# One more wait on GpSimd: the last weights' low parts are made after the second attention's queries are split

## The chip, the cores and the metric

The program runs on 8 cores of one Trainium2 chip, one batch element per core, with no exchange between the cores. The time is device microseconds of the slowest core. The median of three runs of the kernel before is 195.33 us (195.15 to 195.89).

## What is computed

Each core has 256 tokens of width 256 and a context of 256 rows. Four blocks add to the tokens: attention with projections, a mixture of 8 experts with capacity 64, attention without projections (causal), and a mixture in which every token takes its two best of 8 output matrices, beside a shared one. The change lies between the second block and the fourth:

```
x = x + tanh(g_xattn[0]) * L0_attention(layernorm(x), ctx, mask)
x = x + tanh(g_ffn[0])   * L0_experts(layernorm(x))
x = x + tanh(g_xattn[1]) * L1_attention(q=layernorm(x), k=v=ctx, causal)   # 16 heads of 16
x = x + tanh(g_ffn[1])   * L1_ffn(layernorm(x)):
      hid = swiglu(fx @ w1_shared);   shared = swiglu(fx @ w_shared_in) @ w_shared_out
      out = shared + sum_e wdense[:, e] * (hid @ w2[e])
```

## The kernel before

Each engine has its own program, written out by hand in order; semaphores are the only link between them, and nothing is moved by a scheduler. An engine that waits holds up all that stands behind the wait in its program. 128 partitions hold tokens (two tiles of 128) or features.

**Queries of an attention.** `norm(2, ...)` on VectorE (L547) writes the normed tokens to `q32`, one instruction for each token tile. `parts(dve, chain, 1, "q", ...)` (L254 to L262) then splits the float32 queries into three bfloat16 parts, so that the products of the parts give float32 accuracy: a cast (hi), a subtraction (rest `rq`), a cast of the rest (mid), a subtraction (lo). It does so in two halves of 8 heads. The lo part of each half raises `q_lo`. ScalarE (L427, L430) copies the same parts to their other places in `q_nat` and raises `q_copied`. TensorE (`turn_q`, L783) turns `q_nat` with 32 transposes: the first 16 wait for half 0 (`q_lo` at 1), the other 16 for half 1 (`q_lo` at 2).

**The attention.** For each of 4 groups of 4 heads TensorE makes scores (L813, L815), VectorE takes the maximum of each row straight out of PSUM (L569, L570; two instructions a head), and `minus_maximum` writes the negated maxima of a group as two bfloat16 parts: `hi` (L578, reads `mx` in SBUF, writes `mparts` in SBUF) and `lo` (L579, reads `mx` and `mparts`, both in SBUF). TensorE turns these (L825) and adds them to the scores through a matmul (L842); ScalarE takes the exponential (L457); TensorE multiplies by the values (L858). The order on TensorE is the list ORDER: the scores for the maxima of five heads stand ahead of the first L825, and four more heads' ahead of each further one, with the other group's score matmuls between them. TensorE waits at L825 for `lo`; VectorE takes the next group's maxima after that.

**The last weights.** The last block's weights are split into a high part, copied by ScalarE as float32r (L513, raises `w_hi`), and a low part, raw minus high, subtracted by GpSimd (L408, raises `w_lo`). There are seven pieces: six of 128x1024 and one of 128x512. On GpSimd they stand behind `rstd(2)` (the factor of the norm ahead of the second attention) and ahead of `rstd(3)` (the one behind that attention). TensorE waits for all seven ahead of the last block's products (L1078).

TensorE has small matmuls on zeros (`keep_warm`, L770) in places where it would wait: three after each step of a norm and of the query split, one after each of the first heads.

Of the kernel before, what the change touches and what calls it, by code (L numbers as in the profile page):

```python
# [100 lines left out]
def build_program(nc, x, ctxT, ctx, mask, g_xattn, g_ffn, wq, wk, wv, bq, bk, bv, gate0, gate_up, down,  # L101
                  ws_in, w1s, ws_out, w2, wg1, gbias, out):
    with ExitStack() as keep:
        def sem(name):
            return keep.enter_context(nc.semaphore(name))
# [113 lines left out]
        A = [{n: sem(f"{n}_{layer}") for n in NAMES} for layer in range(2)]  # L219
# [30 lines left out]
        def parts(eng, chain, layer, what, src, rest, nat, places, cuts):  # L250

            a = A[layer]
            hi, _, mid, _, lo = places
            made = [chain.add(eng.tensor_copy(part(nat, hi, cuts[0]), src[:, cuts[0]]))]  # L254
            for i, heads in enumerate(cuts):
                eng.wait_ge(chain.sem, made[i])
                eng.tensor_tensor(rest[:, heads], src[:, heads], part(nat, hi, heads), ALU.subtract).then_inc(a[what + "_r"], 1)
                if i + 1 < len(cuts):
                    made.append(chain.add(eng.tensor_copy(part(nat, hi, cuts[i + 1]), src[:, cuts[i + 1]])))
                eng.wait_ge(a[what + "_r"], i + 1)  # L260
                chain.then(eng.tensor_copy(part(nat, mid, heads), rest[:, heads]))
                eng.tensor_tensor(part(nat, lo, heads), rest[:, heads], part(nat, mid, heads), ALU.subtract).then_inc(a[what + "_lo"], 1)  # L262
# [59 lines left out]
        def _(pool):  # L322
# [12 lines left out]
            def rstd(i, factor=1.0):  # L335

                pool.wait_ge(mv_ok[i], TT)
                chain.then(pool.tensor_scalar(rs[i][:, 0, :], mv[i][:, :, 1], EPS, factor, ALU.add, ALU.mult))  # L338
                pool.tensor_tensor(rs[i][:, 1, :], rs[i][:, 0, :], half[:], ALU.pow).then_inc(rs_ok[i], 1)
# [64 lines left out]
            for i, (raw, part_of) in enumerate(PIECES):  # L404
                pool.wait_ge(w_hi, i + 1)
                if i == 0:
                    pool.wait_ge(up_ps, CHUNKS - 2)
                pool.tensor_tensor(part_of[LO], raw, part_of[HI], ALU.subtract).then_inc(w_lo, 1)  # L408
            rstd(3)

# [2 lines left out]
        def _(act):  # L413
# [8 lines left out]
            def copies(layer, what, src, rest, nat, places, cuts):  # L422

                a = A[layer]
                _, (first, last), _, second, _ = places
                for i, heads in enumerate(cuts):
                    act.activation(rows_of(nat, heads)[:, :, first:last, :], reps(src, heads, last - first), ACT.Copy)\  # L427
                       .then_inc(a[what + "_copied"], 1)
                    act.wait_ge(a[what + "_r"], i + 1)
                    act.activation(part(nat, second, heads), rest[:, heads], ACT.Copy).then_inc(a[what + "_copied"], 1)  # L430
# [740 lines left out]
```

## Time and profile before

The page is of core 2, the slowest of 8 cores.

| | |
|---|---|
| median of three runs | 195.33 us |
| the profiled execution, first to last instruction (span) | 194.4 us |
| spans of the 8 cores | 191.3 to 194.4 us |
| PE busy | 165.3 us (85%) x1127 |
| DVE busy | 101.1 us (52%) x247 |
| ACT busy | 63.8 us (33%) x102 |
| POOL busy | 37.7 us (19%) x57 |
| chain that ended last | PE 61%, DVE 25%, DMA 4%, POOL 3%, ACT 2% |
| DMA | mean 159 GB/s over the span |

PE is TensorE, DVE is VectorE, ACT is ScalarE, POOL is GpSimd. The span is what one execution took from its first to its last instruction on this core; it is the only time that the page has of that execution. The shares of the chain say on which engine the end of the program depended for how long. A busy time does not say that the engine worked all the while: a duration counts from the start of an instruction to its end.

### The profile page before, as it was taken

To read this page: it belongs to the slowest core of one execution; us is meant where nothing else is said; L and a number is where in the kernel's file an instruction comes from. 1 tells how busy PE (TensorE), PEld (TensorE's weight loads), DVE (VectorE), ACT (ScalarE), POOL (GpSimd) and SP (SyncE) were. 2 spreads that over 40 slices of the span, in tenths; PEclk is the share of its full clock that TensorE was granted. 3 is DMA by queue.
4 is the path that set the end of the run, shared out by engine and by line. 5 is a ranking of instruction groups with operands and counts; after the bars stand their busy time and mean duration, and the time that the engine had idled before them with its cause. 6 is when DMAs were issued, how large, how long until landed. Compare 5 with 4: busy or idle time off the path is not lost.

```text
span 194.4 us, 2878 instructions; the slowest of 8 cores (191.3 to 194.4 us)
## 1 busy us (share of the span) xinstructions
PE 165.3 (85%) x1127; PEld 99.1 (51%) x1127; DVE 101.1 (52%) x247; ACT 63.8 (33%) x102; POOL 37.7 (19%) x57
## 2 busy tenths in 40 slices
PE   6787799997698999999999997533399998899993
PEld 2566646652474344444534454100377864399883
DVE  0459898736498021011210212799949746455654
ACT  2045726671470042220222049411053561243000
POOL 2189940001000400000000000799500000100000
PEclk9979789999979999999999999965559999998888
DMA  5699999999300089999999993000000000000000
GB/s 129 161 241 308 351 330 356 330 325 334 142 3 0 2 236 283 295 330 364 300 351 319 339 340 145 0 0 0 0 0 2 3 0 3 0 0 3 0 27 27
DMA packets 5341, 31.01 MB, mean 159 GB/s; under 512 B 1360, under 2 KB 2000, under 8 KB 3152
## 3 DMA queue, kind: packets, MB, share of 16 engines
q1 hardware_dynamic: 5328, 30.83, 49.1%
q8 instruction: 9, 0.15, 0.3%
q14 instruction: 4, 0.03, 0.1%
HBM read 30.56 MB, written 0.26 MB: 159 GB/s over the span
## 4 chain that ended last, share of the span: by engine, by line
PE 61%; DVE 25%; DMA 4%; POOL 3%; ACT 2%; issue 2%; SPq 1%; POOLq 0%; DVEq 0%; ACTq 0%
PE ps L999 14%; PE ps L1078 10%; PE ps L1023 7%; DMA maski<-in_mask 4%; PE ps L858 3%; PE ps L840 3%; PE ps L783 3%; PE ps L842 3%; DVE q L547 2%; PE ps L1010 2%; PE ps L770 2%; PE ps L1030 2%; DVE q_nat L254 2%; PE ps L976 2%; DVE mx L567 2%
## 5 line engine op out<-in xcount | busy, mean ns | idle before, releaser
L770 PE MATMUL ps<-zerosb 128*128 128x512 bf16 x87 | 27.6, 429 | 11.5 <-DVE q L547 4.0
L999 PE MATMUL ps<-gu_s,k_t 128*64 128x512 f32 x128 | 30.5, 600 | 0.0
L457 ACT ACTIVATE probs<-ps 128x512 f32<-128x512 f32 (+1 forms) x32 | 17.3, 544 | 18.6 <-PE ps L844 10.1
L695 DVE TENSOR_TENSOR probs<-probs,ps 128x512 f32<-128x512 f32 x8 | 5.5, 688 | 34.2 <-PE ps L999 32.7
L338 POOL TENSOR_SCALAR rs<-mv 128x2 f32<-128x2 f32 x4 | 0.8, 193 | 110.0 <-DVE mv L542 110.0
L770 PEld LDWEIGHTS ps<-zerosb 128*128 128x128 bf16 x87 | 8.0, 106 | 24.0 <-DVE q L547 4.5
L840 PE MATMUL ps<-q_t,k_t 99*128 99x256 bf16 (+1 forms) x64 | 15.8, 260 | 0.1
L492 ACT ACTIVATE probs<-ps 128x512 f32<-128x512 f32 x8 | 4.8, 598 | 32.0 <-PE ps L999 32.0
L1023 PE MATMUL ps<-wd_s,probs 128*64 128x256 f32 x128 | 15.2, 381 | 0.0
L842 PE MATMUL ps<-mT,head_row 128*128 128x256 bf16 x64 | 15.0, 260 | 0.0
L999 PEld LDWEIGHTS ps<-gu_s,k_t 128*64 128x64 f32 x128 | 8.3, 136 | 12.4 <-issue 11.7
L1023 PEld LDWEIGHTS ps<-wd_s,probs 128*64 128x64 f32 x128 | 8.9, 137 | 6.7 <-issue 3.1
L783 PE MATMUL ps<-identb,q_nat 128*99 128x128 bf16 (+1 forms) x64 | 6.3, 283 | 7.0 <-DVE q_nat L262 4.7
L408 POOL TENSOR_TENSOR w_lo<-w_s,w_hi 128x1024 fp32r<-128x1024 f32 x5 | 11.8, 2378 | 0.0
L567 DVE TENSOR_REDUCE mx<-ps 128x2 f32<-128x512 f32 x16 | 10.6, 686 | 1.5 <-PE ps L810 1.3
L783 PEld LDWEIGHTS ps<-identb,q_nat 128*99 128x99 bf16 (+1 forms) x64 | 5.8, 176 | 8.4 <-issue 5.6
L756 DVE SCALAR_TENSOR_TENSOR xn<-ps,wd,xn 128x256 f32<-128x256 f32 x14 | 6.8, 484 | 3.2 <-PE ps L1078 2.8
L858 PE MATMUL ps<-probs,v_aug 128*32 128x256 f32 (+1 forms) x128 | 7.7, 358 | 0.4 <-ACT probs L457 0.3
L840 PEld LDWEIGHTS ps<-q_t,k_t 99*128 99x128 bf16 (+1 forms) x64 | 6.2, 97 | 3.2 <-ACT probs L457 1.8
L813 PE MATMUL ps<-k_t,q_t 96*128 96x128 bf16 (+1 forms) x32 | 6.9, 270 | 0.1
L1078 PE MATMUL ps<-w_hi,hid_hi 128*128 128x512 f32 x16 | 6.9, 433 | 0.0
L1078 PE MATMUL ps<-w_hi,hid_lo 128*128 128x512 f32 x16 | 6.9, 433 | 0.0
(207 smaller groups left out, 309.3 us busy)
## 6 DMA issues: line engine op xcount, KB each, us to landing
gu_s<-in_gate_up SPq DMA_DIRECT2D x8, 2048.0 KB, 17.7
wd_s<-in_down SPq DMA_DIRECT2D x8, 1024.0 KB, 18.4
w_s<-in_w SPq DMA_DIRECT2D x1, 2048.0 KB, 13.3
wsi_s<-in_ws_in SPq DMA_DIRECT2D x1, 512.0 KB, 9.4
w_s<-in_w1s SPq DMA_DIRECT2D x1, 512.0 KB, 10.1
ctxT_s<-in_ctxT SPq DMA_DIRECT2D x1, 256.0 KB, 3.1
wk_s<-in_wk SPq DMA_DIRECT2D x1, 256.0 KB, 3.4
xs<-in_x SPq DMA_DIRECT2D x1, 256.0 KB, 4.7
```

The lines of the kernel that those rows point to most:

```text
L408: pool.tensor_tensor(part_of[LO], raw, part_of[HI], ALU.subtract).then_inc(w_lo, 1)
L457: act.activation(probs[g % 2][:, h, 0:width], bank(SCORE_K[h % 2])[:, 0:width], ACT.Exp).then_inc(a["p_ok"], 1)
L567: dve.tensor_reduce(mx[:, :, n], b.rearrange("p (t k) -> p t k", t=TT), AX, ALU.max).then_inc(a["mx_ok"], 1)
L770: pe.matmul(bank(b).rearrange("p (a b) -> p a b", a=4), zerosb[:], bcast(zerosb[:], 1, 4), start=True, stop=True, skip_group_check=True)
L783: last = pe.transpose(bank16(b)[0:rows, hh * S + t * P:hh * S + (t + 1) * P], nat[:, GH * g + hh, t, 0:rows], identb[:])
L813: pe.matmul(b[:, t * P:t * P + (t + 1) * P], q, kt[0:rows, n, 0:(t + 1) * P], start=True, stop=False, skip_group_check=True)
L840: pe.matmul(to, kt[0:rows, n, t * P:(t + 1) * P], q_t[0:rows, n, lo:S], start=True, stop=False, skip_group_check=True)
L842: last = pe.matmul(to, head_row[:, h, :], mT[:, g, lo:S], start=False, stop=layer == 0, skip_group_check=True)
L858: last = pe.matmul(bank(VALUES[g % 2])[32 * hh:32 * hh + 32, lo:S], v_aug[layer][:, t, GH * g + hh, :], probs[g % 2][:, hh, t * S:t * S + ...
L999: last = pe.matmul(bank(banks[j % 2])[64 * e:64 * e + 64, :], xin[:, d, 2 * pair + e, :], gu_s[j % GU_SLOTS][:, w, e, d, :], start=(d == 0 ...
L1023: last = pe.matmul(bank(DOWN)[64 * e:64 * e + 64, 0:D], hT_s[:, j % 2, i, 64 * e:64 * e + 64], wd_s[j % WD_SLOTS][:, e, i, :], start=(c == ...
L1078: last = pe.matmul(dst, stationary(a, k), moving(b, k), start=(k == 0 and i == 0), stop=(k == inner - 1 and i == len(PART_PRODUCTS) - 1))
```

## The change

Ahead of the first of its seven subtractions, GpSimd now waits for one semaphore more: that VectorE has written the lo parts of both halves of the second attention's queries.

```diff
             for i, (raw, part_of) in enumerate(PIECES):
                 pool.wait_ge(w_hi, i + 1)
                 if i == 0:
                     pool.wait_ge(up_ps, CHUNKS - 2)
+                    pool.wait_ge(A[1]["q_lo"], 2)
                 pool.tensor_tensor(part_of[LO], raw, part_of[HI], ALU.subtract).then_inc(w_lo, 1)
             rstd(3)
```

No instruction is added, removed or reordered on any engine.

## Rows read from the trace of the kernel before

**Rows 1.** Chain that ended last: start us, us, engine, output, line, count.
```profile
123.56 4.78 DVE q L547 x2
128.36 2.33 DVE q_nat L254
...
137.90 1.37 DVE q_nat L262
139.41 3.62 PE ps L783 x32
...
171.39 19.29 PE ps L1078 x102
```

**Rows 2.** Timeline of POOL, 123 to 139: start, us, engine, line, operation, shapes [idle before].
```profile
123.49 9.39 POOL L408 TENSOR_TENSOR w_lo<-w_s,w_hi 128x1024 fp32r<-128x1024 f32 x4
132.84 2.53 POOL L408 TENSOR_TENSOR wsi_lo<-wsi_s,wsi_hi 128x1024 fp32r<-128x1024 f32 x1
135.33 2.38 POOL L408 TENSOR_TENSOR w_lo<-w_s,w_hi 128x1024 fp32r<-128x1024 f32 x1
137.68 1.30 POOL L408 TENSOR_TENSOR wso_lo<-wso_s,wso_hi 128x512 fp32r<-128x512 f32 x1
```

**Rows 3.** Timeline of DVE: another norm, and the query split's last three instructions.
```profile
48.08 0.73 DVE L547 TENSOR_SCALAR xn<-xs,mv,rs 128x256 f32<-128x256 f32 x2 [1.13 <-POOL rs L339]
...
139.19 0.41 DVE L257 TENSOR_TENSOR rq<-q,q_nat 128x256 f32<-128x256 f32 x1
139.63 0.30 DVE L261 CAST q_nat<-rq 128x256 bf16<-128x256 f32 x1
139.97 0.43 DVE L262 TENSOR_TENSOR q_nat<-rq,q_nat 128x256 bf16<-128x256 f32 x1
```

**Rows 4.** Windows: stretch, length, busy by engine (count), granted TensorE clock, DMA.
```profile
128.00:139.00 11.00, 2.93 (x6) 0.57 (x6) 10.90 (x6) 1.59 (x3) 10.98 (x6) 0.50 0.00 0
139.00:145.00 6.00, 5.59 (x46) 5.09 (x47) 3.17 (x9) 3.27 (x4) 0.00 (x0) 0.50 0.00 0
145.00:150.00 5.00, 4.75 (x52) 3.37 (x51) 4.64 (x19) 1.13 (x3) 0.00 (x0) 1.00 0.00 0
```

**Rows 5.** Timeline of PE around the wait for the normed queries.
```profile
123.58 0.82 PE L770 MATMUL ps<-zerosb 128*128 128x512 bf16 x3 [0.24 <-POOL rs L339]
128.39 1.46 PE L770 MATMUL ps<-zerosb 128*128 128x512 bf16 x3 [3.98 <-DVE q L547]
```

**Rows 6.** Timeline of DVE, second attention: first maxima, and `minus_maximum` of three groups.
```profile
143.60 0.29 DVE L569 TENSOR_REDUCE mx<-ps 128x1 f32<-128x128 f32 x1 [2.41 <-PE ps L815]
...
144.14 0.29 DVE L569 TENSOR_REDUCE mx<-ps 128x1 f32<-128x128 f32 x1
...
146.28 0.17 DVE L578 TENSOR_SCALAR mparts<-mx 128x8 bf16<-128x8 f32 x1
146.49 0.17 DVE L579 SCALAR_TENSOR_TENSOR mparts<-mx,mparts 128x8 bf16<-128x8 f32 x1
...
149.31 0.17 DVE L578 TENSOR_SCALAR mparts<-mx 128x8 bf16<-128x8 f32 x1
...
152.58 0.17 DVE L578 TENSOR_SCALAR mparts<-mx 128x8 bf16<-128x8 f32 x1
```

**Rows 7.** Timelines of DVE and of POOL, first attention, 23 to 27.
```profile
23.87 2.73 DVE L567 TENSOR_REDUCE mx<-ps 128x2 f32<-128x512 f32 x4 [0.64 <-PE ps L810]
...
23.53 1.15 POOL L257 TENSOR_TENSOR rk<-ctx_s,k_nat 128x512 f32<-128x512 f32 x1
...
25.47 1.15 POOL L262 TENSOR_TENSOR k_nat<-rk,k_nat 128x512 bf16<-128x512 f32 x1
```

**Rows 8.** Timelines of DVE and of POOL, 10 to 13.
```profile
10.50 0.69 DVE L257 TENSOR_TENSOR rk<-k,k_nat 128x512 f32<-128x512 f32 x1
...
10.60 0.65 POOL L354 TENSOR_SCALAR maskr<-maskr 128x2 f32<-128x2 f32 x1
...
12.77 0.20 POOL L358 TENSOR_TENSOR maskp<-maskr,maskp 128x2 bf16<-128x2 f32 x1
```

## The prediction

> **What bounds the kernel now.** I read the chain of waits first, from the end of the expert block on. It passes through the norm and the query split on VectorE, without a break from 123.56 to 139.41, and then goes to TensorE's transposes [rows 1]. These are seven instructions (two norms, five of the split's first half) on 128x256 elements, so I looked for what the same forms cost elsewhere. Two norms took 0.73 us near 48, and the second half of the same split ran at 0.41, 0.30 and 0.43 us [rows 3], against 2.3 to 2.4 us each in the chain. The reader is to see one shape at two prices. GpSimd's timeline has the reason: its subtractions fill 123.49 to 138.98 without a gap, at 2.35 us each [rows 2], VectorE makes one instruction for each of GpSimd's, and the price falls back as soon as the last ends. So GpSimd's low parts hold the chain here, though nothing waits for their result: TensorE uses them only at 171.39 [rows 1], 32 us after they are done. The windows show a second cost: the granted clock is 0.50 from 128 to 145, and 1.00 from 145 [rows 4].
>
> **What the change removes.** Nothing is added but a wait. GpSimd starts when VectorE ends the split, and so the seven instructions run alone:
> - norms 0.73 plus a gap of some 0.04;
> - the first half: cast 0.30, subtraction 0.41, cast 0.30, cast 0.30, subtraction 0.43 [rows 3], and four gaps of 0.04: 1.9 us.
> This ends half 0 at 123.56 + 0.77 + 1.9 = 126.25, where before it was 137.90 + 1.37 = 139.27: **13.0 us** earlier. Half 1 takes 1.21 us as before (139.19 to 140.40) and ends at 127.5.
>
> **The clock.** Before, TensorE ended its small matmuls at 124.40 and had nothing until 128.39 [rows 5]; the clock was at 0.50 after that gap and came back at 145, 5.6 us into steady work [rows 4]. That 0.50 is 1.2 GHz, and 1.00 is 2.4 GHz. Now the gap is gone: norm, first subtraction and half 0 come within 2.7 us, with three matmuls after each of the first two. I take the full clock at the start of the attention. Before, 4.34 us lay from the end of half 0 to the first maximum (139.26 to 143.60), nearly all TensorE at half clock: 3.62 for the transposes [rows 1]. At full clock these need 1.8, of which half must wait for half 1, 1.25 us behind half 0; with the first scores that makes 2.5 us, so 1.8 saved. The four heads' maxima took 2.68 to the first `hi` at 146.28; when scores are ahead, a head takes 0.54 (143.60 to 144.14), so 2.2: 0.5 saved [rows 6]. Together **2.3 us**, between 0 (clock stays low) and 2.3. The first `hi` is then due at 126.25 + 2.5 + 2.2 = 131.0, **15.3 us** earlier.
>
> **What the change adds.** GpSimd's 15.5 us now run from 127.6 to 143.2, beside the attention's maxima. Ends by the old pitches [rows 2]: 129.95, 132.3, 134.65, 137.0, 139.5, 141.9, 143.2. Which of VectorE's instructions there do they hold?
> - Maxima, and the copies out of PSUM. Four maxima of the first attention took 2.73 us, 0.68 each, while GpSimd made three instructions from SBUF to SBUF [rows 7]. I cost these at nothing.
> - `hi` and `lo` go from SBUF to SBUF. No row has them beside a GpSimd instruction. The nearest is the mirror image: GpSimd's own operations on two elements took 0.65 beside VectorE's 0.69 us subtraction, but 0.20 beside nothing [rows 8]. So an operation of two elements waits for the whole of a long one of the other engine. Bounds: nothing (below nothing has no mechanism, since less waiting than none isn't possible), or each of the pair waits for the end of a GpSimd instruction. I take the upper bound, to which the row is nearest.
>
> The Trainium skill has a rule that speaks against this change ("SBUF — State Buffer", section "SBUF: two separate sides"): GpSimd and a VectorE instruction that has two SBUF inputs, or runs in a 2-port mode, share one pair of ports, and whoever starts first keeps it for the whole instruction. `lo` has two SBUF inputs and would be held for certain; the maxima read PSUM and would not. By the rule the sum comes out with the stalls worked out below, without it with none; the durations of rows 2 and 3, and rows 7, agree with it.
>
> The stalls, at full clock. `hi` of group 0 is ready at 131.0, waits to 132.3, and `lo` behind it, whose data come 0.2 us later, misses that gap and waits to 134.65: done 134.8, not 131.4: 3.4 us. Behind a `lo` the next `hi` follows after 2.65 (146.66 to 149.31 [rows 6]): 137.45. It waits to 139.5, its `lo` to 141.9, done 142.05, not 137.85: 4.2 us. Group 2 comes 2.9 us later, at 144.95, and GpSimd is done. **7.6 us** of stalls. With the shorter instructions that GpSimd may have when VectorE takes no turns (1.15 us for 512 elements [rows 7], so 2.1 to 2.3) it is some 6. Both stalls are on the path: TensorE waits at L825 for `lo`, VectorE's next maxima stand behind `lo`.
>
> Queued behind GpSimd's new wait are its seven subtractions and the last norm's factor. The subtractions end at 143, the products need them at about 163, the factor is needed at about 158: 15 us of cover.
>
> Sum: 15.3 - 7.6 = 7.7 off the span of 194.4: 186.7. TensorE now idles 3 to 4 us at each of the two stalls, as long as the idle behind which the clock was at 0.50 before. At half clock group 1's work (2.65 us, TensorE without a pause) takes 5.3: its `hi` comes at 140.1, waits to 141.9, `lo` to 143.2, done 143.35, 1.3 us later; group 2, still slow, can add up to 2.9. So 0, or 1.3 to 4.2; I take 0.7, since the clock may hold. That makes a span of 187.4. The median of the runs is 0.9 above the profiled span, so **188.3 us**.
>
> **Rivals.**
> 1. Only `lo` is held (`hi` has one SBUF input of 8 elements). `lo` waits to 132.3, then to 137.0, then to 141.9: 1.05 + 1.65 + 1.65 = 4.3 us. Span 194.4 - 15.3 + 4.3 = 183.4, time 184.3. For it: `hi` is of another kind than rows 8's partner; against it: casts and norms with one SBUF input were held too [rows 1].
> 2. Neither is held, being too short to matter: span 179.1, time 180.0. Against it rows 8.
> 3. The stalls let the clock fall for good and phases are unlucky: a third group is held (up to 4.2 us more), or the slow clock lasts into the part where TensorE works without pause. 4 to 5 us over the forecast's sum: 191 to 193.5.
> 4. Slower: every VectorE instruction that writes to SBUF is held, the maxima too. Then VectorE makes one instruction for each of GpSimd's, as before: 7 in 15.5 us, which take some 2 us alone, so 13.5 us are lost, and the clock is lost again (2.3), with 1 to 2 more in the stretch after. 13.0 - 13.5 - 1.5: span 196.4, time 197.3. It decides from the point where stalls pass the 13.0 us. Against it stand four maxima at full speed [rows 7].
> 5. The change does nothing: VectorE's slowness had another cause, as ScalarE reading the same `q32`. ScalarE was busy 1.59 of 11 us [rows 4], so it holds little. Time 195.3.
>
> **Chances.** Forecast 0.52 (own range 185.8 to 191.0), rival 1 0.18, rival 2 0.10, rival 3 0.13, rival 4 0.04, rival 5 0.03. A measurement of this kernel can tell about 0.5% (1 us) from no change. Faster than 194.3 come the first four, 0.93; within it rival 5 and a bit of 4, 0.03; slower 0.04. The range runs from 182.0, which leaves rival 2 out, to 192.0, which leaves out the upper half of rival 3 and what is behind it.
>
> **What would show it.** The two norms near 0.4 us each and the split at 0.3 to 0.43; GpSimd's first subtraction right behind the second L262. A clock of 1.00 when the transposes start. L578 and L579 at 1 to 2.5 us in two groups and at 0.17 in the others, L569 and L570 unchanged at 0.29 and 0.41. TensorE idle ahead of L825. I am wrong if L578 or L579 stay at 0.17 beside GpSimd's subtractions, if the maxima grow, or if the clock falls between the stalls for more than 5 us.

## The result and the profile after

| | before | after |
|---|---|---|
| median of the runs | 195.25 us (195.15 to 195.89, 4 runs) | 189.07 us (188.84 to 190.77, 4 runs) |
| ratio, 95% interval | | 0.970 (0.965 to 0.975) |
| span of the profiled execution, slowest core | 194.4 us (core 2) | 187.1 us (core 0) |
| spans of the 8 cores | 191.3 to 194.4 | 184.3 to 187.1 |
| DVE busy | 101.1 us | 92.6 us |

The change saves 6.2 us, 3%. The forecast was 188.3 us, with a span of 187.4. In some executions the cores of one die show a lower granted clock than the others and the whole takes longer (193.6 us in one of four of e1_tiny, where the other three took 180.3 to 181.2), and the times of the experiments below leave such executions out.

The page after is of core 0, the page before of core 2; the query split starts at 123.69 here and at 123.56 there, so moments can be compared with 0.13 us taken off.

The split first. These are rows of VectorE's timeline after, from the norm on; they answer to [rows 1] and [rows 3]:

```profile
123.69 0.73 DVE L548 TENSOR_SCALAR q<-xs,mv,rs 128x256 f32<-128x256 f32 x2 [1.10 <-POOL rs L339]
124.46 0.30 DVE L254 CAST q_nat<-q 128x256 bf16<-128x256 f32 x1
124.79 0.42 DVE L257 TENSOR_TENSOR rq<-q,q_nat 128x256 f32<-128x256 f32 x1
125.13 0.29 DVE L259 CAST q_nat<-q 128x256 bf16<-128x256 f32 x1
125.33 0.29 DVE L261 CAST q_nat<-rq 128x256 bf16<-128x256 f32 x1
125.65 0.43 DVE L262 TENSOR_TENSOR q_nat<-rq,q_nat 128x256 bf16<-128x256 f32 x1
```

Seven instructions that took 15.7 us now take 2.4 (123.69 to 126.08). GpSimd's timeline shows where its work went; the brackets of the first row hold its new wait, and the rows answer to [rows 2]:

```profile
127.38 9.25 POOL L409 TENSOR_TENSOR w_lo<-w_s,w_hi 128x1024 fp32r<-128x1024 f32 x4 [3.73 <-DVE q_nat L262]
136.58 2.35 POOL L409 TENSOR_TENSOR wsi_lo<-wsi_s,wsi_hi 128x1024 fp32r<-128x1024 f32 x1
...
141.19 1.26 POOL L409 TENSOR_TENSOR wso_lo<-wso_s,wso_hi 128x512 fp32r<-128x512 f32 x1
```

And this is what it meets in the attention, VectorE's timeline after, answering to [rows 6]:

```profile
131.10 0.96 DVE L579 TENSOR_SCALAR mparts<-mx 128x8 bf16<-128x8 f32 x1
132.09 2.26 DVE L580 SCALAR_TENSOR_TENSOR mparts<-mx,mparts 128x8 bf16<-128x8 f32 x1
134.28 0.28 DVE L570 TENSOR_REDUCE mx<-ps 128x1 f32<-128x128 f32 x1
...
138.36 0.61 DVE L579 TENSOR_SCALAR mparts<-mx 128x8 bf16<-128x8 f32 x1
139.00 2.25 DVE L580 SCALAR_TENSOR_TENSOR mparts<-mx,mparts 128x8 bf16<-128x8 f32 x1
...
145.80 0.17 DVE L579 TENSOR_SCALAR mparts<-mx 128x8 bf16<-128x8 f32 x1
146.01 0.17 DVE L580 SCALAR_TENSOR_TENSOR mparts<-mx,mparts 128x8 bf16<-128x8 f32 x1
```

`lo`, eight elements a partition, takes 2.26 us in the two groups that fall into GpSimd's stretch and 0.17 in the next. The first maximum behind it takes its 0.28, and all sixteen of this form take 0.28 or 0.29. TensorE waits for `lo` in these two groups, as its timeline after shows (the turns of the maxima of the first three groups):

```profile
134.41 0.37 PE L826 MATMUL ps<-identb,mparts 128*8 128x128 bf16 x2 [3.06 <-DVE mparts L580]
141.31 0.38 PE L826 MATMUL ps<-identb,mparts 128*8 128x128 bf16 x2 [2.45 <-DVE mparts L580]
148.31 0.28 PE L826 MATMUL ps<-identb,mparts 128*8 128x128 bf16 x2
```

Late in each of the two waits its clock falls, and it stays low behind them. The windows after show that (stretch, length, busy and counts of PE, PEld, DVE, ACT and POOL, granted clock, DMA):

```profile
124.00:131.00 7.00, 6.53 (x65) 3.91 (x63) 5.87 (x19) 4.87 (x7) 3.62 (x2) 1.00 0.00 0
131.00:134.00 3.00, 0.35 (x3) 0.01 (x1) 2.93 (x3) 0.00 (x0) 3.00 (x2) 1.00 0.00 0
134.00:137.00 3.00, 2.59 (x17) 1.85 (x18) 2.29 (x8) 0.00 (x0) 3.00 (x3) 0.50 0.00 0
137.00:141.00 4.00, 1.86 (x23) 1.57 (x20) 3.28 (x5) 1.47 (x3) 4.00 (x2) 0.93 0.01 2
141.00:147.50 6.50, 6.19 (x50) 4.38 (x51) 3.21 (x12) 1.47 (x3) 1.45 (x2) 0.50 0.01 3
147.50:158.00 10.50, 10.11 (x134) 7.30 (x132) 5.93 (x20) 4.87 (x10) 0.00 (x0) 0.99 0.01 2
```

At the start of the attention the clock is at 1.00, where before it was at 0.50 until 145 [rows 4]. On this core it falls with each of the two stalls and comes back each time. On cores 2 and 3 of the same execution it falls with the second alone.

### The profile page after: what moved, and what is told of

It reads as the page before. It is cut to its first block, busy times and chain, and to the rows that moved or that the text cites. A ratio compares the mean times of both kernels' runs of the same rounds, so it can differ in the third digit from the quotient of the medians.

```text
span 187.1 us, 2877 instructions; the slowest of 8 cores (184.3 to 187.1 us)
## 1 busy us (share of the span) xinstructions
PE 162.1 (87%) x1126; PEld 96.4 (52%) x1127; DVE 92.6 (49%) x247; ACT 63.8 (34%) x102; POOL 37.3 (20%) x57
## 4 chain that ended last, share of the span: by engine, by line
PE 63%; DVE 23%; DMA 4%; ACT 3%; issue 2%; SPq 2%; POOL 1%; POOLq 0%; DVEq 0%; ACTq 0%
PE ps L1000 15%; PE ps L1079 9%; PE ps L1024 8%; PE ps L859 4%; DMA graw<-in_g_ffn 4%; PE ps L841 3%; PE ps L843 3%; DVE mx L568 3%; DVE mparts L580 3%; PE ps L784 2%; PE ps L1011 2%; PE ps L1031 2%; PE ps L977 2%; PE ps L771 2%; PE ps L909 2%
## 5 line engine op out<-in xcount | busy, mean ns | idle before, releaser
L771 PE MATMUL ps<-zerosb 128*128 128x512 bf16 x87 | 25.9, 407 | 4.3 <-DVE zerosb L618 1.0
L841 PE MATMUL ps<-q_t,k_t 99*128 99x256 bf16 (+1 forms) x64 | 16.8, 276 | 0.1
L843 PE MATMUL ps<-mT,head_row 128*128 128x256 bf16 x64 | 16.2, 275 | 0.0
L859 PE MATMUL ps<-probs,v_aug 128*32 128x256 f32 (+1 forms) x128 | 8.4, 383 | 0.4 <-ACT probs L458 0.3
L814 PE MATMUL ps<-k_t,q_t 96*128 96x128 bf16 (+1 forms) x32 | 7.7, 293 | 0.3 <-DVE mx L571 0.2
L570 DVE TENSOR_REDUCE mx<-ps 128x1 f32<-128x128 f32 x16 | 4.6, 289 | 6.3 <-PE ps L816 6.0
L816 PE MATMUL ps<-causal_q,identb 128*128 128x128 bf16 x32 | 7.6, 255 | 0.0
L826 PE MATMUL ps<-identb,mparts 128*8 128x128 bf16 x16 | 2.4, 237 | 5.9 <-DVE mparts L580 5.8
L845 PE MATMUL ps<-causal_k,identb 128*128 128x128 bf16 x32 | 7.2, 242 | 0.0
## 6 DMA issues: line engine op xcount, KB each, us to landing
wd_s<-in_down SPq DMA_DIRECT2D x8, 1024.0 KB, 18.2
```

Source lines behind the costliest of these rows:

```text
L771: pe.matmul(bank(b).rearrange("p (a b) -> p a b", a=4), zerosb[:], bcast(zerosb[:], 1, 4), start=True, stop=True, skip_group_check=True)
L814: pe.matmul(b[:, t * P:t * P + (t + 1) * P], q, kt[0:rows, n, 0:(t + 1) * P], start=True, stop=False, skip_group_check=True)
L816: last = pe.matmul(b[:, 2 * t * P:(2 * t + 1) * P], identb[:], causal_q[:], start=False, stop=True, skip_group_check=True)
L841: pe.matmul(to, kt[0:rows, n, t * P:(t + 1) * P], q_t[0:rows, n, lo:S], start=True, stop=False, skip_group_check=True)
L843: last = pe.matmul(to, head_row[:, h, :], mT[:, g, lo:S], start=False, stop=layer == 0, skip_group_check=True)
L859: last = pe.matmul(bank(VALUES[g % 2])[32 * hh:32 * hh + 32, lo:S], v_aug[layer][:, t, GH * g + hh, :], probs[g % 2][:, hh, t * S:t * S + ...
```

## The experiments

The theory: GpSimd's subtractions hold VectorE's instructions from SBUF to SBUF, large in the kernel before, `hi` and `lo` in the changed one; the idle this gives TensorE lets the clock fall. e2_again is e2_between timed once more. Ratios are to the kernel before on the same chip.

| run | what is different from the changed kernel | time | ratio to before |
|---|---|---|---|
| e1_tiny | GpSimd subtracts 2 elements a piece | 180.8 | 0.922 (0.911 to 0.934) |
| e2_between, e2_again | pieces between the `lo` and `hi` of the groups | 178.8 (one run); 183.6 | -; 0.926 (0.923 to 0.929) |
| after_again | nothing | 192.0 | 0.971 (0.967 to 0.974) |
| e3_quarters | pieces in four instructions | 189.4 (one run) | 0.97 |
| e4_warm | TensorE kept busy in the stalls | 187.9 | 0.958 (0.951 to 0.966) |
| e5_memset | memsets for subtractions | 185.3 (one run) | 0.94 |
| e6_quarters_before | quarters, no new wait | 191.0 (one run) | 0.96 |
| e7_order | quarters, other order of pieces | 190.5 (one run) | 0.98 |
| e8_halves | pieces in two instructions | 185.0 (one run) | 0.95 |

e2_again, after_again, e5_memset and e6_quarters_before ran on a chip on which the kernel before takes 197.96 us; the others on chips with 195.0 to 195.5.

### e1_tiny: without the long subtractions

```diff
-                pool.tensor_tensor(part_of[LO], raw, part_of[HI], ALU.subtract).then_inc(w_lo, 1)
+                pool.tensor_tensor(part_of[LO][:, 0, 0:2], raw[:, 0, 0:2], part_of[HI][:, 0, 0:2], ALU.subtract).then_inc(w_lo, 1)
```

By the other lines of this edit TensorE takes the high part of the last weights where it took the low one, so the result is not that of the whole computation.

> The changed kernel, but each of GpSimd's seven subtractions covers 2 elements a partition, and TensorE uses the high part of the last weights in place of the low part (same matmuls, same count). So the low parts are left out of the computation. Theory (GpSimd's subtractions hold hi and lo of minus_maximum, and the idle of TensorE lets the clock fall): L579 and L580 at 0.17 us in all groups, the clock at 1.00 from the split to the end of the attention; from the first hi to the second L826 3.5 us and not 10.2, and on to the third 4.2 and not 7.0: 9.5 us less than the changed kernel's 189.1, so 179.6. Rival (the stalls and the slow clock come from the early start of the attention itself, not from GpSimd): no change, 189.

Measured 180.8 us. VectorE's timeline, core 4, and the row of the last products from the chain:

```profile
130.99 0.17 DVE L579 TENSOR_SCALAR mparts<-mx 128x8 bf16<-128x8 f32 x1
131.20 0.17 DVE L580 SCALAR_TENSOR_TENSOR mparts<-mx,mparts 128x8 bf16<-128x8 f32 x1
...
156.09 19.25 PE ps L1079 x102
```

From the first `hi` to the last block's products it takes 25.1 us (130.99 to 156.09); in the changed kernel it takes 34.7 (131.10 to 165.79). The clock stays at 1.00 from 124 to 158. The 9.6 us between them were forecast as 9.5. The time is 1.2 above the forecast's 179.6, and this page's core ran the last products in 19.25 us, where other cores take 17.5. The granted clock tells them apart: 0.81 from 165 to 174 on this core, where core 0 of the changed kernel has 1.00 from 167 to 182. Cores 2 and 3 have the long one before and after (19.2 to 19.3), cores 4 to 7 here, and none in e2_between. GpSimd is what costs, and the attention that starts early is innocent.

### e4_warm: the clock alone

```diff
                 def turn_maxima(g):
+                    if layer and g < 2:
+                        pe.wait_ge(a["qt_ok3"], 1)
+                        keep_warm((13, 10)[g], 7)
                     pe.wait_ge(a["m_ok"], g + 1)
```

> The whole computation. The changed kernel with 13 and 10 small matmuls on zeros more on TensorE ahead of its waits for lo of groups 0 and 1 (2.8 and 2.2 us at the full clock), into a bank that is free. Theory (the stalls of hi and lo are set by GpSimd's instructions alone, so they stay; the clock falls because TensorE idles there, and the slow stretch behind the second stall costs 2.8 us, the one behind the first nothing): clock 1.00 throughout, stalls as before, 186.3. Rival (the slow clock is hidden behind other waits): 189. Second rival (the clock falls all the same, or the matmuls push the work behind them): 189 to 190.

Measured 187.9 us. On core 0 the stalls are all there: `hi` 0.96 and 1.98, `lo` 2.26 twice. The clock is at 1.00 throughout (windows of core 0):

```profile
131.00:139.00 8.00, 7.73 (x60) 4.44 (x57) 7.78 (x13) 1.47 (x3) 8.00 (x5) 1.00 0.01 3
139.00:148.00 9.00, 7.33 (x103) 5.79 (x106) 7.65 (x22) 3.33 (x7) 2.98 (x2) 1.00 0.00 0
```

From the first `hi` to the last products it takes 31.9 us (130.60 to 162.48 on core 0), 2.8 less than in the changed kernel on its core 0. Six more cores have the same 31.9; in the changed kernel the eight cores have 33.4 to 34.7, so that the slow clock costs 1.5 to 2.8 us there, most on core 0. `hi` of group 1 comes 1.35 us sooner behind the first stall (5.91 us after the first `hi`, not 7.26) but waits that much longer (1.98, not 0.61): the first slow stretch is hidden, the second costs. The time fell by 1.2 us against the 189.1 of another chip; by the ratios (0.958 and 0.970, each to the kernel before on its own chip) it is 2.3, with intervals that overlap. The slowest core of this profile took 19.32 us for the last products, and on core 1 the clock fell all the same (0.50 from 141.5 to 144), and it took 33.4 us. So the term is shown on the cores, and only partly in the time.

### e5_memset: what does GpSimd's instruction have to do to hold another

```diff
-                pool.tensor_tensor(part_of[LO], raw, part_of[HI], ALU.subtract).then_inc(w_lo, 1)
+                chain.then(pool.memset(part_of[LO].bitcast(F32), 0.0))
+                pool.memset(part_of[LO].bitcast(F32), 0.0).then_inc(w_lo, 1)
```

> The changed kernel, but each of GpSimd's subtractions is replaced by two memsets of the same tile with zeros, so the low parts are left out of the computation. From the row of 128x480 float32 in 0.53 to 0.63 us a memset of 128x1024 should take 1.1 to 1.3, so 14 of them fill some 16 us, as before, but read nothing from SBUF. Theory (what is held depends on what the two engines read and write: lo, which reads two tiles, meets no reader and is free; hi, which runs faster than one element a cycle, is held): L580 at 0.17, L579 up to 1.2 in two to four groups, the clock holds, 181 to 183. Rival (every SBUF to SBUF operation is held by every GpSimd instruction): both held, L580 at up to 1.2 too, 184 to 186. Second rival (GpSimd's reads do it all): neither held, 180.

Measured 185.3 us on the slower chip, 0.936 of its kernel before. VectorE's timeline on core 1, then two of GpSimd's memsets:

```profile
135.54 1.03 DVE L580 TENSOR_SCALAR mparts<-mx 128x8 bf16<-128x8 f32 x1
136.60 0.17 DVE L581 SCALAR_TENSOR_TENSOR mparts<-mx,mparts 128x8 bf16<-128x8 f32 x1
...
139.42 0.95 DVE L580 TENSOR_SCALAR mparts<-mx 128x8 bf16<-128x8 f32 x1
...
135.59 0.95 POOL L409 MEMSET w_lo<- 128x1024 f32 x1
136.60 0.95 POOL L410 MEMSET w_lo<- 128x1024 f32 x1
```

`hi` starts at 135.54, just ahead of the memset at 135.59, and is held to 136.57, past that one's end; `lo` starts together with the next memset, at 136.60, and takes its 0.17. The second pair is alike, and so is every core. The memset beside `lo` takes its 0.95 too, so neither waits for the other. So an instruction that only writes holds `hi` and not `lo`. By the records `hi` starts first, by 0.05 us, and is held all the same. The two results agree with what the Trainium skill states ("SBUF — State Buffer", "SBUF: two separate sides"): a VectorE instruction with two SBUF inputs meets only a GpSimd instruction that reads SBUF, one in a 2-port mode meets any. That `hi` runs in such a mode no row shows; its hold fits it. Neither rival of this run is left, by these rows; the time alone would not tell, since 185.3 lies in the first rival's range, and with the 2.7 us taken off that this chip takes longer for the kernel before it is 182.6, in the theory's.

### e2_between, e2_again and after_again: the pieces in the gaps

```diff
+            AFTER = {0: ("q_lo", 2), 1: ("m_ok", 1), 2: ("m_ok", 2), 3: ("m_ok", 3), 4: ("m_ok", NG)}
+            pool.wait_ge(w_hi, len(PIECES))
+            pool.wait_ge(up_ps, CHUNKS - 2)
+            for i in (0, 6, 1, 2, 3, 4, 5):
+                raw, part_of = PIECES[i]
+                if i in AFTER:
+                    pool.wait_ge(A[1][AFTER[i][0]], AFTER[i][1])
                 pool.tensor_tensor(part_of[LO], raw, part_of[HI], ALU.subtract).then_inc(w_lo, 1)
```

These lines stand in place of the loop's head and of the two waits in it. The computation is whole.

> The whole computation. GpSimd waits for single steps of the attention: pieces 0 and 6 (2.35 and 1.26 us) after the split, pieces 1, 2, 3 each right behind lo of groups 0, 1, 2, and pieces 4 and 5 behind lo of group 3. Between lo of one group and hi of the next lay 2.65 to 2.9 us, and a piece takes 2.35. Theory (only hi and lo are held, the maxima and the copies out of PSUM are not): no hi or lo waits over 0.3 us, the clock holds, time 179.6 to 181, as without subtractions. Rival (any GpSimd subtraction beside the attention costs, wherever it stands): 185 or more. Second rival (pieces 4 and 5 end too late and hold the output's sums): 182 to 184.

> The same kernel as e2_between, timed in five rounds for an interval. Theory: 179 to 180.5, a ratio of 0.915 to 0.925. Rival (178.84 was a lucky run, and its steady time is that of the changed kernel less a part): 183 or more.

> The changed kernel on the same chip as e2_again. Theory: 189, and e2_again 9 to 9.5 us below it, the same distance as e1_tiny's; stalls of hi and lo in two groups. Rival (the chip's state made the distance): they come within 5 us of each other.

GpSimd and VectorE in e2_between, core 2, and its last products:

```profile
131.21 2.35 POOL L411 TENSOR_TENSOR w_lo<-w_s,w_hi 128x1024 fp32r<-128x1024 f32 x1 [0.60 <-DVE mparts L582]
134.23 2.36 POOL L411 TENSOR_TENSOR w_lo<-w_s,w_hi 128x1024 fp32r<-128x1024 f32 x1 [0.68 <-DVE mparts L582]
...
130.96 0.17 DVE L582 SCALAR_TENSOR_TENSOR mparts<-mx,mparts 128x8 bf16<-128x8 f32 x1
133.78 0.17 DVE L581 TENSOR_SCALAR mparts<-mx 128x8 bf16<-128x8 f32 x1
...
155.86 17.51 PE ps L1081 x102
```

A piece starts 0.08 us behind one group's `lo` and ends at 133.56, 0.22 us ahead of the next `hi`. No `hi` or `lo` takes over 0.17, the clock is at 1.00 from 124 to 158, and from the first `hi` to the last products it takes 25.1 us (130.76 to 155.86), as without subtractions. So the 15.4 us of subtractions cost nothing beside the attention where they meet only instructions that read PSUM. In five rounds the ratio is 0.926; on the same chip the changed kernel has 0.971, 192.0 against 183.6 us: 8.5 us between them, where 9 to 9.5 were expected. The absolute 179 to 180.5 was missed, and the ratio is a thousandth above the expected 0.915 to 0.925. By its number e2_again lies in the rival's range, 183 or more, and the 2.7 us that the chip takes longer for the kernel before don't make up the whole 4.7 us between the two timings. The traces show where the rest lies. In e2_again every core has the same 25.1 us from the first `hi` to the last products (133.57 to 158.67 on core 0). But its first `hi` comes at 131.8 to 134.2 and not at 129.0 to 130.8, and on core 0 the granted clock is 0.81 from 112 to 127, where core 2 of e2_between has 1.00. Four of its cores take 18.2 to 18.3 us for the last products, where all eight of e2_between take 17.5. So the change in the schedule does the same in both, and 178.8 is a favourable single execution. This version is faster than the kernel before and than the changed one.

### e8_halves, e3_quarters, e7_order, e6_quarters_before: shorter instructions

```diff
-                pool.tensor_tensor(part_of[LO], raw, part_of[HI], ALU.subtract).then_inc(w_lo, 1)
+                rows, cols = raw.shape[1], raw.shape[2]
+                for k in range(4):
+                    if rows == 4:
+                        at = (slice(None), slice(k, k + 1))
+                    else:
+                        n = cols // 2
+                        at = (slice(None), slice(k // 2, k // 2 + 1), slice(k % 2 * n, k % 2 * n + n))
+                    last = pool.tensor_tensor(part_of[LO][at], raw[at], part_of[HI][at], ALU.subtract)
+                last.then_inc(w_lo, 1)
```

e8_halves takes `range(2)` and halves of the rows; e7_order takes the pieces as (4, 5, 6, 0, 1, 2, 3), behind one wait for all high parts; e6_quarters_before drops the wait for the split.

> The whole computation. The changed kernel with each piece in four instructions of 256 elements (the small one 128). Theory (a held instruction waits for the end of one GpSimd instruction, whatever its length): pieces of some 0.6 us, so hi waits 0.3 and lo 0.6 at most in each of the four groups, 2 to 4 us in all in place of 6.7, and TensorE idles too short for the clock to fall (2.8 saved): 182 to 185. Rival (what is lost goes by GpSimd's bytes, not by its instructions): 188 to 190.

Measured 189.4 us, in the range of the rival, but not for its reason. VectorE's timeline, core 0:

```profile
130.27 0.45 DVE L587 TENSOR_SCALAR mparts<-mx 128x8 bf16<-128x8 f32 x1
130.76 0.64 DVE L588 SCALAR_TENSOR_TENSOR mparts<-mx,mparts 128x8 bf16<-128x8 f32 x1
134.05 0.78 DVE L587 TENSOR_SCALAR mparts<-mx 128x8 bf16<-128x8 f32 x1
134.87 0.64 DVE L588 SCALAR_TENSOR_TENSOR mparts<-mx,mparts 128x8 bf16<-128x8 f32 x1
138.39 6.30 DVE L587 TENSOR_SCALAR mparts<-mx 128x8 bf16<-128x8 f32 x1
```

and what GpSimd did meanwhile (that line's instructions from 138 to 145: shortest, median and longest in ns, first and last start):

```profile
L416 POOL TENSOR_TENSOR wsi_lo<-wsi_s,wsi_hi x4: 750/758/762, 137.5 to 139.5; 128x256 fp32r<-128x256 f32 x4
L416 POOL TENSOR_TENSOR w_lo<-w_s,w_hi x4: 760/763/765, 140.2 to 142.2; 128x256 fp32r<-128x256 f32 x4
L416 POOL TENSOR_TENSOR wso_lo<-wso_s,wso_hi x4: 497/498/502, 142.9 to 144.2; 128x128 fp32r<-128x128 f32 x4
```

Four holds are of about one short instruction (0.45 to 0.78 us, beside instructions of 0.75), as the theory had it. The fifth runs from 138.39 over the ten instructions that follow, to 144.69, where GpSimd's stream ends. On seven cores it is so; on core 7 group 2 is held 0.54 and group 3 2.14, again to the stream's end, and that core's span is 179.6 us against 184.2 to 187.7 of the others. The theory that a held instruction waits for the end of one GpSimd instruction falls for short ones.

> The whole computation. e3_quarters with the pieces in another order: 4, 5, 6 first, then 0 to 3. In e3_quarters hi of group 2 was held 6.3 us, over eight GpSimd instructions, on seven cores, and it came while GpSimd worked on piece 4. Theory A (the long hold goes with the tiles of pieces 4 to 6): now hi of group 0, which comes in piece 4 or 5, is held for several instructions, and those of the later groups for one: 0.4 to 0.8. Theory B (it goes with the moment at which hi comes against GpSimd's instruction, whatever the tile): hi and lo of groups 0 and 1 as in e3_quarters (0.45, 0.64, 0.78, 0.64), and the long one again in group 2 or 3 or nowhere.

Measured 190.5 us. VectorE's timeline, core 2, and the last of GpSimd's rows (four of the seven pieces, in 16 instructions):

```profile
129.60 0.45 DVE L587 TENSOR_SCALAR mparts<-mx 128x8 bf16<-128x8 f32 x1
...
133.38 10.60 DVE L587 TENSOR_SCALAR mparts<-mx 128x8 bf16<-128x8 f32 x1
...
132.99 10.96 POOL L416 TENSOR_TENSOR w_lo<-w_s,w_hi 128x256 fp32r<-128x256 f32 x16
```

Group 0's `hi` and `lo` (0.45 and 0.64), now beside piece 5, are held for one instruction. Six cores have the long hold in group 2, now beside pieces 0 to 3, 6.7 us; core 2 has it in group 1, from 133.38 to 143.98, over some fifteen instructions and again to the end of the stream; core 6 in group 3. So it does not go with the tiles, and theory A falls. Theory B, that the moment decides, isn't shown by that: in e3_quarters group 2's `hi` starts 0.90 us behind the first instruction of piece 4 both on core 2 (138.61 and 137.71) and on core 7 (138.18 and 137.28), and it is held 6.27 us on the one and 0.54 on the other. To 0.01 us the moment is the same, so what decides stays open.

> The whole computation. The kernel before (no wait added), with each piece in four instructions as in e3_quarters, so that they run beside the query split. Theory A (a held instruction waits for the end of one GpSimd instruction): each of VectorE's seven takes some 0.7 us in place of 2.4, half 0 is done 12 us earlier, and the rest of the stream (17.7 us in e3) hits the first two groups: 184 to 188. Theory B (with short instructions VectorE can miss every gap till the stream ends, as hi of group 2 did in e3_quarters, 6.3 us): single instructions of 3 to 17 us in the split, 190 to 197.

Measured 191.0 us, on the slower chip 0.96 of its kernel before. The large instructions of the split are held for one short one each (VectorE, core 7):

```profile
126.21 1.53 DVE L555 TENSOR_SCALAR q<-xs,mv,rs 128x256 f32<-128x256 f32 x2 [1.10 <-POOL rs L339]
127.77 0.70 DVE L254 CAST q_nat<-q 128x256 bf16<-128x256 f32 x1
...
130.84 0.83 DVE L262 TENSOR_TENSOR q_nat<-rq,q_nat 128x256 bf16<-128x256 f32 x1
...
142.85 2.42 DVE L586 TENSOR_SCALAR mparts<-mx 128x8 bf16<-128x8 f32 x1
```

Half 0 takes 5.5 us (126.21 to 131.67), 10.2 less than before; theory A had 12. Theory B is wrong for the split; in the attention the long hold is there: `hi` of group 1 is held to the end of the stream on five of eight cores, for 1.73 to 2.42 us, and for 0.50 on the other three. In the one run that there is, shorter instructions alone bring about what the change brings on that chip (191.0 against 192.0), without its wait.

> The whole computation. The changed kernel with each piece in two instructions (512 elements, the small one 256), the wait for the split as in the changed kernel. Theory (a hold lasts to the end of the instruction that runs): hi up to 1.2 us, lo 1.1 in each group hit, two or three groups, some 4 to 5 us in all, and TensorE's idle too short for the slow clock: 183 to 186 on a chip where the kernel before takes 195.3. Rival (a held hi can miss more than one gap, as with quarters): one hi of 2.4 us or more, 187 to 191.

Measured 185.0 us, in the theory's range, but one part of the theory failed: the clock fell in spite of the shorter stalls, on core 1 to 0.57 in the mean from 131 to 143, and for a time on every core. `hi` takes 0.29 to 1.24 and `lo` 0.64 or 1.18 where they are held, in two or three groups, with one exception: on core 0 `hi` of group 2 takes 2.17 us (141.44 to 143.61), again to the end of the stream. So the rival's long hold is there too, on one core of eight.

## Why the prediction was right, and where it was not

**What the change removes.** 13.0 us for half 0 was right, and 0.3 short: it ends at 126.08, which is 125.95 in the time of before, where I had 126.25. Every instruction is within 0.02 us of its forecast; but some start ahead of the end of the one before (L259 at 125.13, L261 at 125.33), where I had counted a gap.

**The clock at the start.** 2.3 us was forecast and 2.0 measured. The clock is at 1.00. From the end of half 0 to the first maximum (128.74) it takes 2.66 us, where 2.5 was forecast, and from there to the first `hi` (131.10) 2.36, where 2.2 was forecast. Those 0.3 us and the 0.3 of the split cancel: the first `hi` is 15.3 us earlier than in [rows 6], as forecast, partly by luck.

**The maxima and copies from PSUM.** At nothing, right: 0.28 and 0.41 beside GpSimd's subtractions, and e2_between puts all of the subtractions beside them and loses no time.

**The stalls.** The mechanism and the two groups were right, and their size was too large. Taken from `hi`'s start to the second L826, forecast and measured are 11.1 and 10.2 us (131.10 to 141.31). GpSimd's ends lay 0.4 to 0.9 us ahead of mine, since it started 0.3 us sooner and takes 2.30 us from one piece's start to the next, where before it took 2.36 in the mean beside VectorE's large instructions. The sum's 7.6 was 6.7.

**The clock in the stalls.** This term was mis-sized, and it is the step that missed. I had 0, or 1.3 to 4.2 us, and took 0.7. The clock fell behind the second stall on all eight cores, and behind the first on six. The stretch behind the first stall cost nothing, since `hi` would have waited for GpSimd anyway: on core 2, where the clock held there, `hi` of group 1 is held 1.96 us and not 0.61, and the second `lo` ends 10.2 us behind the first `hi` all the same (129.15 to 139.31). Behind the second stall, from one L826 to the next, it took 7.0 us on core 0 (141.31 to 148.31), where before it took 4.2 (TensorE, core 2, before):

```profile
149.75 0.28 PE L825 MATMUL ps<-identb,mparts 128*8 128x128 bf16 x2
153.90 0.27 PE L825 MATMUL ps<-identb,mparts 128*8 128x128 bf16 x2
```

That is 2.8 us, and on core 0 e4_warm gives just these 2.8 back; over the eight cores the slow clock costs 1.5 to 2.8. Between the stalls it is at 0.50 for 3.4 us (134.0 to 137.4), less than the 5 that I had named as a sign of being wrong; behind the second stall, where I had named no such sign, it is at 0.50 for 6.8. A value near the middle of the range was due: the only row on such an idle, 4 us long [rows 5], showed the clock at 0.50 behind it.

**The sum.** 15.3 less 6.7 less 2.8 is 5.8; the split's start to the last products went from 47.8 to 42.1 us (123.56 to 171.39, 123.69 to 165.79), 5.7. The span fell by 7.3, since this page's core took 17.5 us for the last products, and that of before 19.3 [rows 1]; the median fell by 6.2. So the stalls were 0.9 us too dear and the clock 2.1 too cheap, 1.2 us in all. That the span came out at 187.1 for 187.4 is luck: those 1.2 us and the 1.8 of the last products cancel in part. The 0.9 us from the span to the median was 2.0 (187.1 to 189.07), and the total is 188.3 against 189.1.

**The rivals.** "Only `lo` is held" is refuted by `hi` at 0.96 and 0.61. "Neither is held" didn't happen, but its price of 180.0 was near: e1_tiny, which takes the hold away, has 180.8. Of rival 3 the slow clock came, at 2.8 us, and the third group not. "Every instruction is held" and "nothing changes" are refuted by the rows above. I wrote that no row has `hi` beside a GpSimd instruction. That holds for core 2. Cores 0, 6 and 7 of the same execution have it; VectorE and GpSimd of core 0, before:

```profile
26.40 0.97 DVE L578 TENSOR_SCALAR mparts<-mx 128x8 bf16<-128x8 f32 x1
27.40 0.17 DVE L579 SCALAR_TENSOR_TENSOR mparts<-mx,mparts 128x8 bf16<-128x8 f32 x1
...
26.19 1.15 POOL L262 TENSOR_TENSOR k_nat<-rk,k_nat 128x512 bf16<-128x512 f32 x1
```

`hi` is held until GpSimd's subtraction ends, and `lo` behind it finds GpSimd done. This would have settled rivals 1 and 2 ahead of time.

## What to carry to other kernels

Where VectorE's instructions from SBUF to SBUF take several times what the same form takes elsewhere, look for GpSimd's stream beside them; moving that stream pays as far as what it meets afterwards reads PSUM, and the smallest instruction on the path is held as long as the largest. Let GpSimd wait for single steps, so that each of its instructions falls into a gap that is longer than itself: that was worth 8.5 us more than moving the stream as a whole. And where one core's trace lacks an overlap, look at the other cores of the same execution.

## What the runs showed of the hardware that I had not expected

- A held instruction of eight elements can wait over many of GpSimd's instructions. With 256 elements each (0.75 us) `hi` was held 6.3 us on seven cores of e3_quarters and 10.6 us on one of e7_order, always to the end of GpSimd's stream; with 512 elements it happened on one core of eight; with 1024 on none. The split's large instructions were never held so. What decides it is open: the order of the pieces and their tiles don't (e7_order), and the same moment of `hi`, to 0.01 us, gave 6.27 us on one core and 0.54 on another (e3_quarters).
- GpSimd hardly pays. A piece took 2.30 us from start to start in the changed kernel, beside four held instructions of VectorE, and 2.36 in the kernel before, beside seven.
- An instruction of GpSimd that only writes holds `hi` (one SBUF input) for 0.95 to 1.03 us and leaves `lo` (two SBUF inputs) at 0.17 (e5_memset).
